# A decoder layer on one core: the dt columns computed with half of z, other PSUM banks for keys and queries, a finer VectorE list, and two more banks for the last scores

## The chip, the cores and the metric

The kernel runs on one core of one Trainium2 chip. The metric is the device time of one launch in microseconds (us), median of several runs. TensorE is called PE below, VectorE DVE, ScalarE ACT, GpSimd POOL.

## The reference, cut to what matters

```python
x = x + mamba2(layernorm(x))         # 8 sequences of 256 tokens, 256 wide
x = x + xattn(layernorm(x), ctx)     # 12 heads of 64 over 256 context rows
x = x + ffn(layernorm(x))            # ternary weights, 8-bit activations, inner width 1024

zxbcdt = x @ in_proj_w.T             # 512 z, 768 xBC, 8 dt columns
xBC = silu(conv4(xBC));  dt = softplus(dt + dt_bias)
S = exp(dt*A)*S + (xh*dt) B^T;  y = S C + D*xh        # 8 heads, over 256 tokens
y = rmsnorm(y * silu(z)) * norm_w @ out_proj_w.T

q = layernorm(layernorm(x) @ Wq); k = layernorm(kv @ Wk); v = kv @ Wv
out = softmax(q k^T / 8) v @ Wo + bo
h = relu(Qa(x) @ Qw(gate).T)**2 * (Qa(x) @ Qw(up).T);  y = Qa(h) @ Qw(down).T
```

## The kernel before

Tokens of one sequence (a "batch" below, 8 in all) lie in two tiles of 128 partitions. Nothing is tiled by a compiler: each engine has a list of named steps, written out in the tables `FIRST` (batch 0), `ORDER` (one turn of the loop) and `LAST` (the end), and `turns` issues them in that order. Steps wait for each other through semaphores that count per batch. In one turn PE works on the mixer of one batch (names with m), the keys, values and queries of the one before (k, q), its heads (h) and the output projection and feed-forward part of an older one (o, f). A suffix -1 in `ORDER` sets a step one turn back; @7 in `LAST` is batch 7.

PSUM has eight banks: `A0` to `A3` for mixer, values and feed-forward, `C0` to `C3` (bank4 to bank7; `bank45` is `C0` and `C1` together) for keys, queries and heads.

The steps that matter here:

- `m3` transposes the normalized x, ACT's `m4` copies it to `xnT`. `m5` (L649) multiplies `xnT` with the 8 dt columns of `w_in`, `mx0` to `mx5` (L637) with the 768 xBC columns, `m9a` and `m9b` (L657) with the 512 z columns, one token tile each. Softplus (`softplus_steps`) runs in sixteen small DVE instructions laid between the convolution's taps (`m7`, `m8`, `m10`, L1259), and its result `dta` (`m11`, L1247) releases POOL's `steps` (L525), which the decay products `m13d` (L674) wait for.
- `k5`, `k5b`, `q5`, `q5b` (L610) compute keys and queries, one token tile each; DVE takes their statistics (`wide_stats`, in `k6`, `k7`, `q6`, `q7`), POOL the inverse root, DVE the shift, ACT the normalization; `k9` and `q9` transpose them and `k10`, `k10c`, `q10`, `q10c` scale them out of three banks.
- `hs0` to `hs5` (L800) are the scores of two heads each, into `C0` and `C1`. DVE takes the maxima of both (`hx`, L1423), ACT the exponentials (`he0` to `he11`, L1080), PE transposes (`ht`, L815) into the one bank `C2`, ACT copies (`hc`, L1090), PE weighs the values (`hw`, L831). `hb` (L846) spreads the inverse sums, DVE multiplies them in (`hu0` to `hu2`, L1441), `o2a` and `o2b` (L856) project out.
- `o3`, `f0`, `f2` (L1450 to L1475) add, normalize and quantize; `f3` transposes; `f50` to `f53` (L885, two token tiles by two halves) are the gate and up products, each followed by relu and square on ACT and a product on DVE (L1496). `f6`, `f7` take the largest hidden value and a scale, `f9a`, `f9b` rescale, `f10a`, `f10b` (L1524) round, `f11a`, `f11b` (L897) transpose, `f12a`, `f12b` (L1530) copy, `f13a`, `f13b` (L907) multiply down, `f14` writes the output tile. `m5` of a later batch writes the bank that `f12a` reads.

Of the kernel before, what the change touches and what calls it, by code (L numbers as in the profile page):

```python
# [63 lines left out]
ROW, NROW = offsets(ROWS)  # L64


def decoder_layer(nc, x, ctx_in, cols_in, rows_in, in_proj_t, out_proj_t, wq_in, wk_in, wv_in, wo_in,
                  w_gate_t, w_up_t, w_down_t, out):
# [1513 lines left out]
```

## Time and profile before

| | |
|---|---|
| median of 3 runs | 695.03 us (694.98 to 696.15) |
| the profiled execution | 695.04 us |
| its span, first to last instruction | 693.0 us |
| PE busy | 628.7 us (91%) |
| DVE busy | 503.2 us (73%) |
| ACT busy | 406.4 us (59%) |
| POOL busy | 140.0 us (20%) |

Busy time counts what an engine executes; PE's matmuls overlap, so that the distance from one group's start to the next one's start is its cost, and not the duration printed. A fp32 matmul that is no transpose shows as two records.

### The profile page before, as it was taken

The numbers are of one execution on the slowest core, as the hardware profiler recorded it, in microseconds if no ns is written. First come the engines' busy times: TensorE is split into PE (matmuls) and PEld (weight loads), VectorE is DVE, ScalarE is ACT, GpSimd is POOL, SyncE is SP. The second block draws the span as 40 slices with busy tenths as digits, with TensorE's granted clock in tenths as the row PEclk, the third lists the DMA queues.
The fourth block names the chain that finished last, engine by engine and source line by source line (L and its number), as shares of the span: only waits on it lengthen the run. The fifth ranks groups of instructions, "written<-read, shape, count | busy, mean of one in ns | idle before, by whom it ended". The sixth has DMA issues, their size and how long they took to land.

```text
span 693.0 us, 10301 instructions
## 1 busy us (share of the span) xinstructions
PE 628.7 (91%) x3466; PEld 424.4 (61%) x3466; DVE 503.2 (73%) x1325; ACT 406.4 (59%) x1003; POOL 140.0 (20%) x142
## 2 busy tenths in 40 slices
PE   4996899989999999989999999989999999987854
PEld 3574567656775767656675666756675667654532
DVE  3977676779758877679858797588767897556545
ACT  1836585368827686277836587277844687148703
POOL 1431051212310052101501023200613022210000
PEclk9999999999999999999999999999999999999986
DMA  8600000001000000000000000000000000000000
GB/s 315 226 1 0 1 12 20 1 1 31 6 12 0 16 17 16 0 1 17 16 16 0 17 16 17 1 0 17 16 17 0 16 1 1 1 0 1 1 15 16
DMA packets 10851, 15.25 MB, mean 22 GB/s; under 512 B 688, under 2 KB 9264, under 8 KB 10800
## 3 DMA queue, kind: packets, MB, share of 16 engines
...
## 4 chain that ended last, share of the span: by engine, by line
PE 66%; DVE 19%; issue 9%; ACT 4%; POOL 2%; DMA 1%; SPq 0%; DVEq 0%; POOLq 0%; ACTq 0%
PE bank L800 7%; PE bank L610 6%; PE bank L831 6%; PE bank L815 6%; PE bank L856 5%; PE bank L637 5%; PE bank L657 4%; PE bank L733 4%; PE bank L674 4%; PE bank L706 4%; DVE hmax L1503 2%; PE bank L602 2%; PE bank L907 2%; DVE conv L1259 2%; DVE hid L1496 2%
## 5 line engine op out<-in xcount | busy, mean ns | idle before, releaser
L1080 ACT ACTIVATE pbuf<-bank,negmax 128x256 f32<-128x256 f32 x192 | 89.3, 478 | 14.9 <-DVE negmax L1423 14.1
L1423 DVE TENSOR_REDUCE negmax<-bank 128x4 f32<-128x1024 f32 x48 | 58.7, 1223 | 32.7 <-PE bank L800 31.9
L1090 ACT ACTIVATE pbuf<-bank 128x512 f32<-128x512 f32 x96 | 58.1, 605 | 26.1 <-PE bank L815 25.7
L1021 ACT ACTIVATE kn<-bank,k_shift,k_rstd 128x512 f32<-128x512 f32 x16 | 12.5, 778 | 94.4 <-DVE k_shift L1201 94.4
L1259 DVE SCALAR_TENSOR_TENSOR conv<-bank,cols,conv 128x255 f32<-128x255 f32 (+1 forms) x144 | 64.1, 468 | 3.0 <-ACT conv L951 2.6
L815 PEld LDWEIGHTS bank<-ident,pbuf 128*128 128x128 f32 x384 | 42.4, 142 | 34.0 <-issue 23.3
L815 PE MATMUL bank<-ident,pbuf 128*128 128x128 f32 x384 | 60.7, 281 | 2.6 <-ACT pbuf L1090 2.1
L800 PE MATMUL bank<-kT,qT 64*128 64x256 f32 x384 | 55.4, 407 | 3.5 <-ACT pbuf L1080 1.5
L525 POOL TENSOR_TENSOR steps<-upto,dta 128x1024 f32<-128x1024 f32 x16 | 30.7, 1932 | 134.3 <-DVE dta L1247 134.3
L637 PE MATMUL bank<-xnT,w_in 128*128 128x256 f32 x192 | 51.0, 411 | 1.1 <-DVE conv L1259 0.2
L831 PE MATMUL bank<-pbuf,vals 128*64 128x256 f32 x384 | 48.9, 388 | 0.6 <-ACT oT L1098 0.4
L800 PEld LDWEIGHTS bank<-kT,qT 64*128 64x128 f32 x384 | 34.3, 188 | 20.2 <-issue 15.5
L610 PE MATMUL bank<-w_q,xhT 128*128 128x512 f32 (+1 forms) x128 | 43.7, 487 | 2.1 <-issue 1.2
L637 PEld LDWEIGHTS bank<-xnT,w_in 128*128 128x128 f32 x192 | 36.6, 201 | 12.2 <-DVE conv L1259 3.0
L610 PE MATMUL bank<-w_k,cT 128*128 128x512 f32 (+1 forms) x128 | 43.8, 486 | 0.0
L856 PE MATMUL bank<-w_o,oT 128*128 128x256 f32 x192 | 43.3, 382 | 0.4 <-DVE oT L1441 0.4
L610 PE MATMUL bank<-w_v,cT 128*128 128x512 f32 (+1 forms) x128 | 43.0, 486 | 0.0
L1080 ACT ACTIVATION_READ_ACCUMULATOR pbuf<-bank,negmax 128x1 f32 x192 | 40.3, 210 | 0.0
L856 PEld LDWEIGHTS bank<-w_o,oT 128*128 128x128 f32 x192 | 35.8, 190 | 6.9 <-issue 2.3
L610 PEld LDWEIGHTS bank<-w_q,xhT 128*128 128x128 f32 x128 | 23.7, 190 | 19.6 <-issue 17.8
L545 POOL TENSOR_TENSOR xt<-xt,rows 128x512 f32<-128x512 f32 x16 | 29.2, 1828 | 29.2 <-DVE xdt L1318 29.2
L610 PEld LDWEIGHTS bank<-w_v,cT 128*128 128x128 f32 x128 | 24.4, 192 | 16.9 <-issue 15.3
...
## 6 DMA issues: line engine op xcount, KB each, us to landing
x_sb<-in_x SPq DMA_DIRECT2D x8, 256.0 KB, 2.7
c_sb<-in_ctx SPq DMA_DIRECT2D x8, 256.0 KB, 2.7
out<-y_out SPq DMA_DIRECT2D x8, 256.0 KB, 2.2
...
```

Source lines behind the costliest of these rows:

```text
L525: pool.tensor_tensor(steps[:, c, :, :], upto[:, None, :].to_broadcast([P, HEADS, P]), dta[:, c, :, None].to_broadcast([P, HEADS, P]), ALU. ...
L545: pool.tensor_tensor(xd[:, c, :].rearrange("p (h d) -> p h d", h=HEADS), xt[:, c, :].rearrange("p (h d) -> p h d", h=HEADS), rows[:, ROW[" ...
L610: last = pe.matmul(bank[:, 0:n1 - n0], xT[:, k, t * P:(t + 1) * P], w[:, k, n0:n1], start=(k == 0), stop=(k == ND - 1))
L637: last = pe.matmul(bank[:, 0:TOKENS], w_in[:, k, INNER + m * P:INNER + (m + 1) * P], xnT[:, k, :], start=(k == 0), stop=(k == ND - 1))
L800: last = pe.matmul((C0, C1)[i][:, t * TOKENS:(t + 1) * TOKENS], qT[p0:p0 + QDIM, p, t * P:(t + 1) * P], kT[p0:p0 + QDIM, p, :], start=True ...
L815: last = pe.transpose(C2[:, j * TOKENS + t * P:j * TOKENS + (t + 1) * P], prob[:, n % 2, t, j * P:(j + 1) * P], ident[:, :])
L831: last = pe.matmul(C3[QDIM * i:QDIM * (i + 1), c0:c0 + TOKENS], vals[:, j, QDIM * h:QDIM * (h + 1)], probT[:, h % 4, j, :], start=(j == 0) ...
L856: last = pe.matmul(C3[:, t * DIM:(t + 1) * DIM], oT[:, k, t * P:(t + 1) * P], w_o[:, k, :], start=(k == 0), stop=(k == NQ - 1))
L1080: last = act.activation(prob[:, n % 2, t, :], (C0, C1)[n % 2][:, t * TOKENS:(t + 1) * TOKENS], ACT.Exp, bias=negmax[:, n, t:t + 1], accum_ ...
L1090: act.activation(probT[:, n % 4, :, :], C2[:, :].rearrange("p (j t) -> p j t", j=NT), ACT.Copy).then_inc(probT_ready[0], 1)
L1259: dve.scalar_tensor_tensor(conv[:, m, back:TOKENS], (A2, A3, A0, A1, A2, A3)[m][:, 0:TOKENS - back], col("conv_w", m * TAPS + k), conv[:, ...
L1423: dve.tensor_reduce(negmax[:, 2 * p:2 * p + 2, :], C01[:, :, :].rearrange("p h (t j) -> p h t j", t=NT), op=ALU.max, axis=AX.X, negate=Tru ...
```

## The change

The weight columns are laid out on the host as 256 of z, 8 of dt, 256 of z, 768 of xBC. `m5` now computes 264 columns for each token tile, half of z and dt, into `A0` and `A1`; the other half of z is the new `m9`, 256 columns for each tile. ACT's `m10a`, `m10b` and DVE's `m11a`, `m11b` each take one half of z for both tiles. Keys, queries and their transposes lie in `C0`, `C1`, `C2` with `C3` for the last part and for the transposed x, where before they lay in `C1`, `C2`, `C3`, `C0`; the spread inverse sums lie in `C2`, `C3`, `A0`. The third bank of the transposed queries is scaled by ACT instead of DVE. DVE's `k7`, `q7`, `f6`, `f7` are each cut in two (`k6b`, `q6b`, `f6b`, `f7b` are the new parts), and the quantization chain has one link less before `f3` and two less behind it. The odd score pairs of batch 7 go to `A0` and `A1`. The ternary rounding of the up and down weights moves to turns 1 and 2. POOL's sum that releases the next load of x (`m3` on POOL) stands later in its list, behind the skip products of the turn. All order tables are new.

```diff
@@ m5, m9: dt's columns ride with half of z
-                    last = pe.matmul(A1[:, t * HEADS:(t + 1) * HEADS], xnT[:, k, t * P:(t + 1) * P],
-                                     w_in[:, k, INNER + XBC:IN_PROJ], start=(k == 0), stop=(k == ND - 1))
+                    last = pe.matmul((A0, A1)[t][:, 0:Z_HI], xnT[:, k, t * P:(t + 1) * P], w_in[:, k, Z_LO:Z_HI],
...
-        last = pe.matmul((A0, A1)[t][:, :], xnT[:, k, t * P:(t + 1) * P], w_in[:, k, 0:INNER],
+                pe.wait_ge(*at(taps, b, 6 + 5))
+                        last = pe.matmul(A0[:, t * HALF:(t + 1) * HALF], xnT[:, k, t * P:(t + 1) * P], w_in[:, k, Z_HI:XBC_AT],
@@ xbc (mx2, mx3)
-                    if m == 3:
+                    if m in (2, 3):
                         pe.wait_ge(*at(softplus, b, 1))
+                        pe.wait_ge(*at(z_ready, b, 1))
@@ k5, k5b
+                pe.wait_ge(*at(prob_ready, b))
+                project((C0, C1), cT, w_k, 0, k_psum)
+            def k5b(b):
                 if b >= 1:
-                    pe.wait_ge(*at(oT_ready, b - 1, 2))
-                project((C1, C2), cT, w_k, 0, k_psum)
+                    pe.wait_ge(*at(oT_ready, b - 1, 1))
                 pe.wait_ge(*at(x2_ready, b))
-                project((C3, C0), cT, w_k, 1, k_psum)
+                project((C2, C3), cT, w_k, 1, k_psum)
@@ scores
+                    else:
+                        if p >= 2:
+                            pe.wait_ge(*at(prob_ready, b, 2 * (p - 1)))
...
+        def score_banks(b, p):
+            return A01 if b == BATCH - 1 and p % 2 else C01
@@ f2, f2s
-                link(dve.tensor_scalar(fmax[:, :], fmax[:, :], EPS, None, ALU.max))
-                link(dve.reciprocal(finv[:, :], fmax[:, :]))
-                link(dve.tensor_scalar(finv[:, :], finv[:, :], 127.0, None, ALU.mult))
+                link(dve.tensor_scalar(step, fmax[:, :], EPS, 1.0 / 127.0, ALU.max, ALU.mult))
+                link(dve.reciprocal(finv[:, :], step))
@@ ORDER, dve
-                    "f52 f53 f7 f10a q6 f10b f12a q7 f12b q8 q10 m6 f14 hx0 m7").split(),
+                    "f6b f53 f7 f10a f7b q6 f12a q7 q6b f10b q8 f12b m6 m11a q10 f14 hx0 m7").split(),
@@ FIRST, dve
-            "dve": ("m0 m2 k0 m6 k2 m7 m8 mi0 mi1 m10 mi2 m11 mi3 m11a k6 mi4 mi5 m11b k7 m17a k8 m14 m15 w3 m17b "
+            "dve": ("m0 k0 m2 m6 k2 m11a m7 m8 mi0 mi1 mi2 m10 mi3 mi4 m11 m11b k6 k7 mi5 k6b m14 m15 m17a k8 w3 "
```

The first place is PE in a turn of the loop, from `f11a` (L897, `hbuf` is the rounded hidden tile) to the first scores (L800). Before:

```order
L897 MATMUL bank1<-identb,hbuf 128x128 x8
L897 MATMUL bank2<-identb,hbuf 128x128 x8
L649 MATMUL bank1<-w_in,xnT 128x8 x4
L907 MATMUL bank3<-q_down,hbuf 128x256 x8
L637 MATMUL bank2<-xnT,w_in 128x256 x2
L907 MATMUL bank3<-q_down,hbuf 128x256 x8
L602 MATMUL bank45<-ident,qbuf 128x128 x4
L602 MATMUL bank6<-ident,qbuf 128x128 x4
L602 MATMUL bank7<-ident,qbuf 128x128 x4
L800 MATMUL bank45<-kT,qT 128x256 x4
```

And now, where line numbers are those of the changed kernel (L926 transposes `hbuf`, L603 is `m3`, L660 `m5`, L936 the down product, L827 the scores):

```order
L926 MATMUL bank01<-identb,hbuf 128x128 x8
L603 MATMUL bank01<-ident,xn 128x128 x4
L660 MATMUL bank01<-w_in,xnT 128x264 x4
L926 MATMUL bank2<-identb,hbuf 128x128 x8
L936 MATMUL bank3<-q_down,hbuf 128x256 x8
L648 MATMUL bank2<-xnT,w_in 128x256 x2
L612 MATMUL bank45<-ident,qbuf 128x128 x8
L612 MATMUL bank6<-ident,qbuf 128x128 x4
L936 MATMUL bank3<-q_down,hbuf 128x256 x8
L827 MATMUL bank45<-kT,qT 128x256 x4
```

`m3` stands right ahead of `m5`, both stand between the two transposes of the hidden tile, and a down product stands ahead of the scores.

The second place is DVE in the same part of the turn, between the two products of the rounding: from `f10a` to `f12a`. Before (L1190 to L1196 are `q6`, L1524 `f10b`, L1530 `f12a`):

```order
L1524 TENSOR_SCALAR hbuf<-hid 128x1024
L1190 BN_STATS q_stats<-bank45 128x6
L1191 BN_STATS q_stats<-bank6 128x6
L1193 MEMSET hold 128x1
L1194 BN_AGGR q_mv<-q_stats 128x2
L1196 TENSOR_SCALAR q_var<-q_mv 128x1
L1524 TENSOR_SCALAR hbuf<-hid 128x1024
L1530 COPY hbuf<-bank1 128x8x128
```

And now (L1562 is `f10a`, L1538 to L1544 `f7b`, L1224 to L1230 `q6`, L1568 `f12a`):

```order
L1562 TENSOR_SCALAR hbuf<-hid 128x1024
L1538 TENSOR_SCALAR hclip<-hmax,fsize 128x1
L1540 RECIPROCAL hinv<-hclip 128x1
L1542 SCALAR_TENSOR_TENSOR hscale<-hinv,fsize 128x1
L1544 TENSOR_SCALAR hstep<-hclip,wmean 128x1
L1224 BN_STATS q_stats<-bank45 128x6
L1225 BN_STATS q_stats<-bank45 128x6
L1227 MEMSET hold 128x1
L1228 BN_AGGR q_mv<-q_stats 128x2
L1230 TENSOR_SCALAR q_var<-q_mv 128x1
L1568 COPY hbuf<-bank01 128x8x128
```

The scale of the second tile, `f7b`, now stands behind the first rounding, and the second rounding has moved behind `q7`.

The third place is PE at the end, batch 7's first scores. Before (L800 scores, L885 the feed-forward products of batch 6, L815 the transposes of the probabilities):

```order
L800 MATMUL bank45<-kT,qT 128x256 x4
L885 MATMUL bank1<-q_gate,fqT 128x512 x2
L885 MATMUL bank2<-q_up,fqT 128x512 x2
L885 MATMUL bank3<-q_gate,fqT 128x512 x2
L885 MATMUL bank0<-q_up,fqT 128x512 x2
L815 MATMUL bank6<-ident,pbuf 128x128 x4
L800 MATMUL bank45<-kT,qT 128x256 x4
L815 MATMUL bank6<-ident,pbuf 128x128 x4
L885 MATMUL bank1<-q_gate,fqT 128x512 x2
L885 MATMUL bank2<-q_up,fqT 128x512 x2
L800 MATMUL bank45<-kT,qT 128x256 x4
L815 MATMUL bank6<-ident,pbuf 128x128 x8
```

And now (L827 scores, L926 the hidden tile, L842 the transposes, L856 the weighted values):

```order
L827 MATMUL bank45<-kT,qT 128x256 x4
L926 MATMUL bank01<-identb,hbuf 128x128 x8
L842 MATMUL bank6<-ident,pbuf 128x128 x4
L827 MATMUL bank01<-kT,qT 128x256 x4
L842 MATMUL bank6<-ident,pbuf 128x128 x4
L827 MATMUL bank45<-kT,qT 128x256 x4
L856 MATMUL bank7<-pbuf,vals 64x256 x4
L842 MATMUL bank6<-ident,pbuf 128x128 x4
L827 MATMUL bank01<-kT,qT 128x256 x4
L842 MATMUL bank6<-ident,pbuf 128x128 x4
```

The feed-forward products of batch 6 stand ahead of the scores now, and every second pair of scores goes to banks 0 and 1.

## Rows read from the trace of the kernel before

**Rows 1.** The page: busy time, and the PE clock in 40 slices.
```profile
PE 628.7 (91%) x3466; PEld 424.4 (61%) x3466; DVE 503.2 (73%) x1325; ACT 406.4 (59%) x1003; POOL 140.0 (20%) x142
...
PEclk9999999999999999999999999999999999999986
```

**Rows 2.** Busy time by stretch, the end: busy us (xinstructions) of PE, PEld, DVE, ACT, POOL; clock, DMA.
```profile
620.00:693.00 73.00, 48.20 (x297) 29.28 (x295) 38.42 (x85) 36.71 (x91) 1.24 (x2) 0.88 0.02 8
```

**Rows 3.** Timeline of PE, end of batch 4's heads: start, us, what [idle before].
```profile
440.25 2.74 PE L610 MATMUL bank<-w_k,cT 128*128 128x512 f32 x8
442.83 1.89 PE L733 MATMUL bank<-w_out,ygT 128*128 128x256 f32 x8
444.56 2.74 PE L610 MATMUL bank<-w_k,cT 128*128 128x512 f32 x8
```

**Rows 4.** Timeline of PE, the turn that follows.
```profile
466.52 0.62 PE L897 MATMUL bank<-identb,hbuf 128*128 128x128 bf16 x8 [0.86 <-DVE hbuf L1524]
467.21 1.03 PE L649 MATMUL bank<-w_in,xnT 128*128 128x8 f32 x8
468.10 1.03 PE L907 MATMUL bank<-q_down,hbuf 128*128 128x256 bf16 x8
...
472.69 1.14 PE L800 MATMUL bank<-kT,qT 64*128 64x256 f32 x8 [0.21 <-DVE qT L1407]
...
480.75 3.60 PE L657 MATMUL bank<-w_in,xnT 128*128 128x512 f32 x8
484.19 0.60 PE L815 MATMUL bank<-ident,pbuf 128*128 128x128 f32 x4
...
489.09 1.88 PE L674 MATMUL bank<-steps,after 128*128 128x512 f32 x4
...
519.19 2.74 PE L610 MATMUL bank<-w_k,cT 128*128 128x512 f32 x8
```

**Rows 5.** Timeline of DVE in the same turn.
```profile
466.38 0.68 DVE L1530 COPY hbuf<-bank 128x1024 bf16<-128x1024 bf16 x1
...
467.05 0.69 DVE L1190 BATCH_NORM_STATS2 q_stats<-bank 128x6 f32<-128x512 f32 x1
...
468.42 0.68 DVE L1530 COPY hbuf<-bank 128x1024 bf16<-128x1024 bf16 x1
...
473.89 1.23 DVE L1423 TENSOR_REDUCE negmax<-bank 128x4 f32<-128x1024 f32 x1
...
485.25 0.17 DVE L1247 TENSOR_TENSOR dta<-dt,negA 128x16 f32<-128x16 f32 x1
```

**Rows 6.** Timeline of POOL, the step matrices of that turn.
```profile
485.50 3.75 POOL L525 TENSOR_TENSOR steps<-upto,dta 128x1024 f32<-128x1024 f32 x2 [16.38 <-DVE dta L1247]
```

**Rows 7.** Groups of instructions: busy us, mean ns | idle before, releaser.
```profile
L1080 ACT ACTIVATE pbuf<-bank,negmax 128x256 f32<-128x256 f32 x192 | 89.3, 478 | 14.9 <-DVE negmax L1423 14.1
...
L1471 DVE TENSOR_SCALAR finv<-finv 128x2 f32<-128x2 f32 x8 | 1.4, 170 | 0.3
```

**Rows 8.** DMA issues of the page: KB each, us to landing.
```profile
x_sb<-in_x SPq DMA_DIRECT2D x8, 256.0 KB, 2.7
```

**Rows 9.** Timeline of PE, batch 0's dt product.
```profile
11.08 1.85 PE L649 MATMUL bank<-w_in,xnT 128*128 128x8 f32 x8 [0.84 <-ACT xnT L965]
```

**Rows 10.** Timeline of DVE, batch 0's context statistics.
```profile
9.59 0.75 DVE L1171 BATCH_NORM_STATS2 c_stats<-c_sb 128x6 f32<-128x256 f32 x2 [0.54 <-DMA c_sb<-in_ctx]
```

**Rows 11.** Timeline of PE, batch 6's last products to batch 7's output projection.
```profile
601.53 5.32 PE L610 MATMUL bank<-w_k,cT 128*128 128x512 f32 x16
...
624.23 1.13 PE L800 MATMUL bank<-kT,qT 64*128 64x256 f32 x8
...
647.49 1.13 PE L800 MATMUL bank<-kT,qT 64*128 64x256 f32 x8
...
656.01 1.13 PE L846 MATMUL bank<-qbuf,spread 32*128 32x512 f32 x6 [0.79 <-ACT oT L1098]
...
659.22 5.42 PE L856 MATMUL bank<-w_o,oT 128*128 128x256 f32 x24 [0.22 <-DVE oT L1441]
```

More of the change, by code:

```diff
@@ L222, in decoder_layer @@
         y_out = sb("y_out", [P, NT, DIM])
-        A0, A1, A2, A3 = [pb(f"bank{i}") for i in range(4)]
+        A01 = ctx.enter_context(nc.psum_tensor("bank01", [P, 2, BANK], F32))
+        A0, A1 = A01[:, 0, :], A01[:, 1, :]
+        A2, A3 = [pb(f"bank{i}") for i in range(2, 4)]
         C01 = ctx.enter_context(nc.psum_tensor("bank45", [P, 2, BANK], F32))
@@ L369, in decoder_layer @@
         ORDER = {
[3 rows of a table removed]
-                   "mx4 mx5 hs1 ht1 m9a m9b ht2 hs2 ht3 m12 hw0 hw1 ht4 m13d").split(),
[4 rows of a table removed]
-                    "f52 f53 k10c f9a f9b m4 q7 q8").split(),
[3 rows of a table removed]
-                    "f52 f53 f7 f10a q6 f10b f12a q7 f12b q8 q10 m6 f14 hx0 m7").split(),
[3 rows of a table added]
+                   "q5b f11a m3 m5 f11b f13a mx0 q9 f13b hs0 mx1 mx2 mx3 ht0 mx4 mx5 hs1 ht1").split(),
[4 rows of a table added]
+                    "k12b k10 k10c f50 f51 q4 f52 f53 f9a f9b m4 q7").split(),
[3 rows of a table added]
+                    "f6b f53 f7 f10a f7b q6 f12a q7 q6b f10b q8 f12b m6 m11a q10 f14 hx0 m7").split(),
             "pool": ("m18b-11 q7-17 k7-13 m12-12 m18-18 q6-16 m18a-13 q2-12 q1-15 m3-7 k6-10 f1-9 m11-7 k1-17 "
@@ L596, in turn_wide @@
             def turn_wide(src, done):
-                for g, bank in enumerate((C1, C2, C3)):
+                for g, bank in enumerate((C0, C1, C2)):
                     for i in range(2):
@@ L617, in w3 @@
                 pe.wait_ge(*at(kn_ready, 0, NT))
-                pe.matmul(C0[:, 0:3], ones[:, :], wabs[:, :], start=True, stop=True).then_inc(s_wtot, 1)
+                pe.matmul(C3[:, 0:3], ones[:, :], wabs[:, :], start=True, stop=True).then_inc(s_wtot, 1)
             def m3(b):
@@ L636, in step @@
                     for k in range(ND):
-                        last = pe.matmul(bank[:, 0:TOKENS], w_in[:, k, INNER + m * P:INNER + (m + 1) * P], xnT[:, k, :],
+                        last = pe.matmul(bank[:, 0:TOKENS], w_in[:, k, XBC_AT + m * P:XBC_AT + (m + 1) * P], xnT[:, k, :],
                                          start=(k == 0), stop=(k == ND - 1))
@@ L799, in step @@
                             p0 = QDIM * i
-                            last = pe.matmul((C0, C1)[i][:, t * TOKENS:(t + 1) * TOKENS],
+                            last = pe.matmul(banks[:, i, t * TOKENS:(t + 1) * TOKENS],
                                              qT[p0:p0 + QDIM, p, t * P:(t + 1) * P], kT[p0:p0 + QDIM, p, :], start=True, stop=True)
@@ L843, in hb @@
                 pe.wait_ge(*at(o_copied, b, GROUPS))
-                for g, bank in enumerate((C1, C2, C3)):
+                if b < BATCH - 1:
+                    pe.wait_ge(*at(yoff_read, b + 1, 1))
+                else:
+                    pe.wait_ge(*at(hid_ready, b))
+                for g, bank in enumerate((C2, C3, A0)):
                     rows_g = slice(32 * g, 32 * (g + 1))
@@ L914, in _ @@
             turns(pe, ORDER["pe"], FIRST["pe"], LAST["pe"], {
-                "w3": w3, "m3": m3, "m5": m5, **{f"mx{m}": xbc(m) for m in range(NX)}, "m9a": gates(0), "m9b": gates(1), "m12": m12,
+                "w3": w3, "m3": m3, "m5": m5, **{f"mx{m}": xbc(m) for m in range(NX)}, "m9": m9, "m12": m12,
                 "m13": m13, "m13d": m13d, "m14": m14, "m15a": turn_inputs(0), "m15b": turn_inputs(1), "m18a": mix_states(0),
@@ L1126, in _ @@
                 "k8": k8, "k10": k10, "k10c": k10c, "k12a": copy_values(0), "k12b": copy_values(1), "q4": q4, "q7": q7, "q8": q8,
-                "q10": q10, **heads, **{f"f5{u}": squares(u) for u in range(2 * NT)}, "f9a": rescale(0), "f9b": rescale(1)})
+                "q10": q10, "q10c": q10c, **heads, **{f"f5{u}": squares(u) for u in range(2 * NT)}, "f9a": rescale(0), "f9b": rescale(1)})
         @block.vector
@@ L1453, in f0 @@
                 norm_stats(b, [at(x2_ready, b, 1)] * NT, x2, f_stats, f_mv, f_var, f_norm, 5)
-            step, step2, step3, hsize = (fsize[:, i, :] for i in range(4))
+            step, step2, hsize = (fsize[:, i, :] for i in range(3))
             def f2(b):
@@ L1516, in f6, with f6b, f7b @@
                 hidden_size(b, 0)
+            def f6b(b):
+                hidden_step(b, 0)
             def f7(b):
                 hidden_size(b, 1)
+            def f7b(b):
+                hidden_step(b, 1)
             def round_hidden(t):
@@ L1547, in _ @@
                 "m19b": add_skip(1), "m20a": m20a, "m20b": m20b, "m20c": m20c, "m20d": m20d, "m22": m22, "m24": m24, "k0": k0, "k2": k2,
-                "k6": k6, "k7": k7, "k8": k8, "k10": k10, "q0": q0, "q2": q2, "q6": q6, "q7": q7, "q8": q8, "q10": q10,
-                "q10c": q10c, **heads, "o3": o3, "f0": f0, "f2": f2, "f2s": f2s, "f4": f4,
-                **{f"f5{u}": hidden(u) for u in range(2 * NT)}, "f6": f6, "f7": f7, "f10a": round_hidden(0), "f10b": round_hidden(1),
+                "k6": k6, "k6b": k6b, "k7": k7, "k8": k8, "k10": k10, "q0": q0, "q2": q2, "q6": q6, "q6b": q6b, "q7": q7, "q8": q8, "q10": q10, **heads, "o3": o3, "f0": f0, "f2": f2, "f2s": f2s, "f4": f4,
+                **{f"f5{u}": hidden(u) for u in range(2 * NT)}, "f6": f6, "f6b": f6b, "f7": f7, "f7b": f7b, "f10a": round_hidden(0), "f10b": round_hidden(1),
                 "f12a": copy_hidden(0), "f12b": copy_hidden(1), "f14": f14})
```

146 lines of the change are left out of this document (80 added, 66 removed), and 66 rows, old and new, of tables (LAST, ORDER).

## The prediction

> **What bounds the kernel now.** I read the page first: PE is busy 628.7 of 693.0 us, DVE 503.2, ACT 406.4, and PE's clock is at its upper level (2.4 GHz) but for the last slices [rows 1]. The reader is to see one saturated engine. The busy time by stretch shows where it is not saturated: in the last 73 us PE is busy 48.2 us [rows 2], since nothing of a later batch is left to fill its waits. Then I read PE's timeline over one turn. The end of `o2b` (the start of `k5`) lies at 440.25 and again at 519.19, so a turn takes 78.94 us, of which 32.44 us run to the first scores at 472.69 and 46.50 us from there on [rows 3, 4]. The marked waits in these rows are 0.86 us ahead of `f11b` and 0.21 us ahead of `hs0` [rows 4]. So in the turns the time is PE's work with a few waits for DVE; at the end it is a chain from engine to engine.
>
> **The dt columns.** `m5` costs 0.89 us now (467.21 to 468.10) and `m9a` with `m9b` 3.44 us (480.75 to 484.19) [rows 4]: with 8 columns a matmul costs what its weight load costs. Four matmuls of 256 columns cost 1.73 us (442.83 to 444.56) [rows 3]. The new `m9` is four of these, 1.73 us; the new `m5` has 264 columns, 1.73 x 264/256 = 1.78 us. Together 3.51 us instead of 4.33: 0.82 us less per batch, 6.6 us over eight, if no wait comes in. That is the work that goes; the rest is what the waits make of it. ACT and DVE handle as many elements of z as before, so their halves cost nothing new.
>
> **A turn, from `o2b` to the first scores.** I followed the two lists by hand with the durations of the trace. What gets better: the quantization chain ahead of `f3` is one link of 0.17 us shorter [rows 7]; the wait ahead of `f11b` falls from 0.86 to about 0.4 us, because `m3` and the longer `m5` now lie ahead of it; the 0.21 us ahead of `hs0` go, because a down product lies between `q9` and the scores. What gets worse: `m5` writes the bank that `f12a` reads, and `f12a` now stands behind `f10a`, `f7b` and `q6`. A wide statistics step takes 1.37 us (467.05 to 468.42) and `f12a` 0.68 us [rows 5]; PE reaches `m5` about 1.0 us after `q5b`, DVE is through `f12a` about 2.1 us after it, a new wait of 1.1 us. Before, `m5` waited only some tenths for the same copy (466.38 plus 0.68, `m5` at 467.21) [rows 4, 5]. I take 0.3 us less for all of it; the bounds are 1.3 us less (no wait at `m5`) and 1.0 more (`f11b`'s wait stays).
>
> **From the first scores to `o2b`.** `dta` starts 12.56 us after `hs0` (472.69 to 485.25), and the maxima, the taps and softplus fill DVE from 473.89 on [rows 4, 5]; one more silu now lies ahead of it, 12.8 us. POOL needs half of 3.75 us for the first step matrix [rows 6], so `m13d` can't start before 15.0 us after `hs0`. It stands at 16.4 us now (489.09) [rows 4]; with 1.71 us less of `m9` and one transpose group of 0.5 us behind instead of ahead, PE gets there after 14.2 us and waits 0.8 us. At the end of the stretch `o2a` waits 0.45 us for `hu0` to `hu2`, as only `m23b` lies between. Half a microsecond of small waits in the old order goes. Together 0.7 us more; the bounds are 0 and 1.7 (all that `m9` saves). Per turn: 0.82 less, 0.3 less, 0.7 more, about 0.44 us less, six times 2.6 us.
>
> **What costs nothing.** The rounding of the up and down weights goes to DVE's and ACT's idle stretch around `o2b`; without that cover it would cost about 2.5 us twice. `k5` no longer waits for the `hu` steps. The next x is released later by a few microseconds, and its load takes 2.7 us [rows 8] where `m0` follows some ten microseconds on. `q10c` on ACT takes one microsecond from DVE and lies ahead of nothing until `he0`, which waits for the maxima anyway.
>
> **The start.** `k0` now stands ahead of `m2` and waits for the context, 9.59 us [rows 10], so that `m3` starts 2.4 us later. `m5` has 264 columns there while PE is at 1.2 GHz: 1.85 us now against 1.03 in the turn [rows 4, 9], then about 3.6. Against these 4 us stand DVE's waits ahead of the first taps, `m11a` done within them, two weight roundings gone from ahead of `q6`, and `k11b` moved from behind `q9` to ahead of `q3`, 2.6 us of PE work that then fills a wait. I take 0.3 us less, with bounds of 2 less and 4 more. The clock at batch 0 is the lower level after a long wait of PE, by the durations in these rows. The Trainium skill (TensorE: Matmul & The Clock Gate, What's actually happening) says that the gate sets the clock by how busy PE has been. By that rule the later start keeps batch 0 longer at 1.2 GHz, which speaks against the new order; the start would then cost the upper bound, and the sum would be 693.1.
>
> **The end.** From batch 6's heads to its `o2b` I take 0.7 us less: a turn's second half, with `k5` drawn ahead into the wait of the spread sums. From there to batch 7's `o2a` it is 57.69 us (601.53 to 659.22), 22.70 to the first scores and 34.99 behind them [rows 11]. Ahead of the scores `m23b` comes in (1.73), `k5` is out (2.58), the four gate and up products of batch 6 come in (about 3.5) and about 0.6 us of waits: 26.0. Behind them a pair of scores takes 4.65 us now ((647.49 - 624.23)/5) [rows 11], because the same two banks go through PE, DVE and ACT in turn. With two pairs of banks it is ACT and the single transpose bank: four exponentials at 0.48 us apart from the accumulator reads [rows 7], two copies and their hand-overs, by the list 3.5 us. Five times 1.15 is 5.7 us; half a microsecond comes back at `f11a` and `f12a`, which the second pair waits for: 29.7. Sum 55.7, 2.0 us less. The last chain loses 0.2 us (the link) and about 0.4 (`f11b` no longer behind `f13a`), 0.6 us.
>
> **The sum** is made against the profiled execution, 695.04 us, its span of 693.0 and 2.0 around it; that is the median of the runs, 695.03. 0.3 + 2.6 + 0.7 + 2.0 + 0.6 = 6.2 us less: 688.8 us.
>
> **Rivals.** (1) The new waits don't come, since DVE reaches `f12a` and `dta` as early as PE needs them: 7 x 0.82 for the batches behind the first, 7 x 0.3, the start 0.3 and 3.5 at the end: 11.6 less, 683.4. For it: DVE is busy 503 of 693 us; against: it has no gap in the stretches named. (2) The saved work returns as waiting everywhere, `m13d` paying all of the 1.71 us (1.0 more in each of six turns, 6.0), and the end alone is left: 694.8, no change. (3) Slower, by one mechanism: `m5` behind `f12a`. If `f12a` comes one statistics step later than I have it, `m5`, and with it softplus, the taps and the first scores, move 1.4 us in each of seven batches, 9.6 us: 698.4. It decides from 0.9 us of additional wait in each turn. For it: DVE's list between 466 and 474 is full; against: the order shows only `q6` ahead of it.
>
> **How the numbers follow.** A measurement of this kernel tells about 0.2% (1.4 us) from no change. The forecast has 0.50, rival 1 0.22, rival 2 0.12, rival 3 0.16. The range reaches from rival 1's time to just above rival 2's: 683.5 to 695.0. Of the forecast a tenth falls into no change, and of rival 2 a quarter each to either side: faster 0.74, within 0.2% 0.11, slower 0.15.
>
> **What would show it.** In the profile of the changed kernel: `m5` and `m9` cost 1.8 and 1.7 us; a wait of about 1 us ahead of `m5` for the copy of the hidden tile, and one below 1 us ahead of `m13d` for `steps`; none ahead of `hs0`; turns of 78.5 us; batch 7's scores 3.5 us apart; the first `m3` at about 11.6 us. The prediction is wrong if turns are shorter than 77.9 us (rival 1), as long as before (rival 2), or if the start comes more than 2 us later.

## The result and the profile after

The changed kernel takes 693.37 us (median of 20 runs, 688.52 to 695.08) against 694.66 (20 runs, 694.1 to 696.2): the ratio is 0.9964, 95% interval 0.9952 to 0.9976. It is faster, by 1.3 us between the medians and by 2.5 us (0.36%) by the ratio, where I forecast 6.2 us. The new kernel's runs also spread over 6.6 us, the old one's over 2.1. They lie in two groups: 6 runs from 688.52 to 690.71 us and 14 from 692.69 to 695.08, with nothing between. The profiled execution, 693.59 us, is one of the long group.

The page of the changed kernel, engine busy times and PE's clock in 40 slices:

```profile
PE 625.5 (90%) x3466; PEld 427.3 (62%) x3466; DVE 496.5 (72%) x1285; ACT 415.2 (60%) x1019; POOL 138.7 (20%) x142
...
PEclk9999699999999999999999999999999999998987
```

PE does 3 us less, DVE 7 us less. Against [rows 1] there are two new marks: a 6 in the fifth slice, and an 8 in the slice from 622 to 640 us, where batch 7's scores begin (the last slice has a 7 for a 6). PE's timeline of the start (start, us, what, idle time before it and its releaser):

```profile
11.96 1.09 PE L603 MATMUL bank<-ident,xn 128*128 128x128 f32 x4 [11.96 <-DVE xn L1217]
13.88 3.86 PE L660 MATMUL bank<-w_in,xnT 128*128 128x264 f32 x8 [0.84 <-ACT xnT L994]
17.53 4.46 PE L648 MATMUL bank<-xnT,w_in 128*128 128x256 f32 x16
...
59.59 5.40 PE L620 MATMUL bank<-w_q,xhT 128*128 128x512 f32 x16 [1.16 <-issue]
68.64 2.82 PE L612 MATMUL bank<-ident,qbuf 128*128 128x128 f32 x12 [3.65 <-ACT qbuf L1053]
73.82 1.12 PE L603 MATMUL bank<-ident,xn 128*128 128x128 f32 x4 [2.36 <-DVE xn L1217]
75.71 3.86 PE L660 MATMUL bank<-w_in,xnT 128*128 128x264 f32 x8 [0.78 <-ACT xnT L994]
79.36 1.68 PE L648 MATMUL bank<-xnT,w_in 128*128 128x256 f32 x4
80.97 1.14 PE L827 MATMUL bank<-kT,qT 64*128 64x256 f32 x8
```

`m5` costs 3.65 us in batch 0 (answering to [rows 9]) and again in batch 1 (75.71 to 79.36), behind three waits. The first scores of batch 0 lie at 80.97 us. The kernel before, in the same place:

```profile
12.78 4.56 PE L637 MATMUL bank<-xnT,w_in 128*128 128x256 f32 x12
...
55.71 5.40 PE L610 MATMUL bank<-w_q,xhT 128*128 128x512 f32 x16 [1.16 <-issue]
...
71.63 0.66 PE L593 MATMUL bank<-ident,xn 128*128 128x128 f32 x4 [1.46 <-DVE xn L1183]
73.06 1.03 PE L649 MATMUL bank<-w_in,xnT 128*128 128x8 f32 x8 [0.78 <-ACT xnT L965]
73.95 1.73 PE L637 MATMUL bank<-xnT,w_in 128*128 128x256 f32 x4
75.61 1.65 PE L800 MATMUL bank<-kT,qT 64*128 64x256 f32 x6
```

Its `m5` took 0.89 us there and its scores began 5.36 us earlier. The busy time by stretch (PE, PEld, DVE, ACT, POOL, clock, DMA) puts a clock beside it:

```profile
60.00:70.00 10.00, 6.35 (x23) 4.02 (x22) 3.30 (x13) 3.76 (x5) 1.10 (x2) 0.85 0.00 0
70.00:80.00 10.00, 6.87 (x21) 5.18 (x20) 6.38 (x20) 5.96 (x10) 0.69 (x1) 0.50 0.00 0
```

The two lines are the changed kernel's. 0.50 is the lower level, 1.2 GHz, over the whole stretch; the kernel before has 0.83 there. (Between 10 and 20 us the column reads 1.00 while `m5` takes as long as here; there the durations are what to go by.) A turn, to be laid beside [rows 3, 4]:

```profile
466.38 2.02 PE L660 MATMUL bank<-w_in,xnT 128*128 128x264 f32 x8 [0.83 <-DVE hbuf L1568]
468.33 0.62 PE L926 MATMUL bank<-identb,hbuf 128*128 128x128 bf16 x8
...
472.98 1.13 PE L827 MATMUL bank<-kT,qT 64*128 64x256 f32 x8
...
480.99 1.89 PE L668 MATMUL bank<-w_in,xnT 128*128 128x256 f32 x8
482.82 1.08 PE L856 MATMUL bank<-pbuf,vals 128*64 128x256 f32 x8
...
487.96 1.98 PE L684 MATMUL bank<-steps,after 128*128 128x512 f32 x4
...
515.07 5.20 PE L885 MATMUL bank<-w_o,oT 128*128 128x256 f32 x23 [0.16 <-DVE oT L1476]
...
520.32 5.32 PE L620 MATMUL bank<-w_k,cT 128*128 128x512 f32 x16
```

From one first scores to the next it is 78.40 us in each of the six turns. And the end, beside [rows 11]:

```profile
626.25 1.13 PE L827 MATMUL bank<-kT,qT 64*128 64x256 f32 x8 [0.77 <-ACT qT L1069]
629.40 0.61 PE L926 MATMUL bank<-identb,hbuf 128*128 128x128 bf16 x8 [2.02 <-DVE hbuf L1562]
...
630.99 2.08 PE L827 MATMUL bank<-kT,qT 64*128 64x256 f32 x8 [0.43 <-DVE hbuf L1568]
...
634.04 2.08 PE L827 MATMUL bank<-kT,qT 64*128 64x256 f32 x8
...
658.34 1.97 PE L885 MATMUL bank<-w_o,oT 128*128 128x256 f32 x8 [1.11 <-DVE oT L1476]
...
671.62 1.06 PE L914 MATMUL bank<-q_up,fqT 128*128 128x512 bf16 x2
672.47 1.06 PE L914 MATMUL bank<-q_gate,fqT 128*128 128x512 bf16 x2
...
682.52 2.13 PE L926 MATMUL bank<-identb,hbuf 128*128 128x128 bf16 x16 [5.02 <-DVE hbuf L1562]
```

`f11a` waits 2.02 us, and the two score pairs behind it take 2.01 us each, from start to start, instead of 1.07: they run at 1.2 GHz.

The whole difference of the two profiled executions, stretch by stretch: first scores of batch 0 5.36 us later; six turns from there 5.59 less (476.00 to 470.41); batch 6's heads to its `o2b` 0.40 less (49.92 to 49.52); from there to batch 7's `o2a` 0.25 less (57.69 to 57.44); from there to the end 0.62 less (33.78 to 33.16). Sum 1.5 less, the spans' 693.0 to 691.5.

### The profile page after: what moved, and what is told of

It is laid out like the page before. It is cut to its first block, busy times and chain, and to the rows that moved or that the text cites. A ratio compares the mean times of both kernels' runs of the same rounds, so it can differ in the third digit from the quotient of the medians.

```text
span 691.5 us, 10277 instructions
## 1 busy us (share of the span) xinstructions
PE 625.5 (90%) x3466; PEld 427.3 (62%) x3466; DVE 496.5 (72%) x1285; ACT 415.2 (60%) x1019; POOL 138.7 (20%) x142
## 4 chain that ended last, share of the span: by engine, by line
PE 43%; issue 29%; DVE 15%; ACT 6%; POOL 5%; DMA 1%; SPq 0%; POOLq 0%; DVEq 0%; ACTq 0%
PE bank L620 7%; PE bank L885 5%; PE bank L842 4%; PE bank L684 4%; PE bank L716 4%; PE bank L856 4%; PE bank L827 3%; PE bank L743 3%; POOL steps L535 2%; ACT kT L1069 2%; POOL q_rstd L522 1%; DVE hmax L1533 1%; ACT relu L1143 1%; DVE hid L1526 1%; ACT relu L1141 1%
## 5 line engine op out<-in xcount | busy, mean ns | idle before, releaser
L842 PE MATMUL bank<-ident,pbuf 128*128 128x128 f32 x384 | 61.9, 284 | 1.9 <-ACT pbuf L1124 1.6
L842 PEld LDWEIGHTS bank<-ident,pbuf 128*128 128x128 f32 x384 | 41.9, 143 | 31.4 <-issue 26.3
L535 POOL TENSOR_TENSOR steps<-upto,dta 128x1024 f32<-128x1024 f32 x16 | 31.3, 1970 | 142.0 <-DVE dta L1281 142.0
L827 PE MATMUL bank<-kT,qT 64*128 64x256 f32 x384 | 56.3, 413 | 1.5 <-ACT qT L1069 0.8
L856 PE MATMUL bank<-pbuf,vals 128*64 128x256 f32 x384 | 49.4, 391 | 1.3 <-ACT pbuf L1124 1.3
L648 PE MATMUL bank<-xnT,w_in 128*128 128x256 f32 x192 | 48.9, 399 | 1.0 <-DVE conv L1293 0.2
L827 PEld LDWEIGHTS bank<-kT,qT 64*128 64x128 f32 x384 | 34.2, 191 | 19.6 <-issue 11.3
L885 PE MATMUL bank<-w_o,oT 128*128 128x256 f32 x192 | 43.3, 382 | 2.1 <-DVE oT L1476 2.1
L885 PEld LDWEIGHTS bank<-w_o,oT 128*128 128x128 f32 x192 | 35.8, 190 | 9.2 <-issue 4.6
L522 POOL TENSOR_TENSOR q_rstd<-q_var,minus_half 128x1 f32<-128x1 f32 x16 | 11.5, 716 | 125.1 <-DVE q_var L1230 125.1
L856 PEld LDWEIGHTS bank<-pbuf,vals 128*64 128x64 f32 x384 | 24.7, 137 | 17.4 <-issue 6.5
```

Of the source, the lines that this page charges most:

```text
L535: pool.tensor_tensor(steps[:, c, :, :], upto[:, None, :].to_broadcast([P, HEADS, P]), dta[:, c, :, None].to_broadcast([P, HEADS, P]), ALU. ...
L648: last = pe.matmul(bank[:, 0:TOKENS], w_in[:, k, XBC_AT + m * P:XBC_AT + (m + 1) * P], xnT[:, k, :], start=(k == 0), stop=(k == ND - 1))
L827: last = pe.matmul(banks[:, i, t * TOKENS:(t + 1) * TOKENS], qT[p0:p0 + QDIM, p, t * P:(t + 1) * P], kT[p0:p0 + QDIM, p, :], start=True, s ...
L842: last = pe.transpose(C2[:, j * TOKENS + t * P:j * TOKENS + (t + 1) * P], prob[:, n % 2, t, j * P:(j + 1) * P], ident[:, :])
L856: last = pe.matmul(C3[QDIM * i:QDIM * (i + 1), c0:c0 + TOKENS], vals[:, j, QDIM * h:QDIM * (h + 1)], probT[:, h % 4, j, :], start=(j == 0) ...
L885: last = pe.matmul(C3[:, t * DIM:(t + 1) * DIM], oT[:, k, t * P:(t + 1) * P], w_o[:, k, :], start=(k == 0), stop=(k == NQ - 1))
```

## The experiments

This table holds the marks of every kernel's profiled execution. Times are us: first scores of batch 0; from batch 7's first scores to its `o2a`; from there to the end of the span; the median of the runs; the ratio to the kernel before, run on the same chip, with its 95% interval.

| kernel | scores 0 | to `o2a` 7 | to the end | median | ratio |
|---|---|---|---|---|---|
| before | 75.61 | 34.99 | 33.78 | 694.66 | |
| changed | 80.97 | 32.09 | 33.16 | 693.37 | 0.9964 (0.9952-0.9976) |
| again | 80.84 | 32.12 | 33.18 | 693.42 | 0.9968 (0.9953-0.9982) |
| m2_first | 76.21 | 30.87 | 32.16 | 686.58 | 0.9890 (0.9871-0.9909) |
| k11b_back | 80.54 | 30.98 | 33.22 | 692.59 | 0.9968 (0.9956-0.9979) |
| both_back | 78.73 | 31.03 | 33.26 | 690.60 | 0.9935 (0.9923-0.9947) |
| f10a_early | 75.90 | 32.10 | 33.17 | 688.51 | 0.9902 (0.9887-0.9918) |
| end_apart | 76.10 | 30.85 | 32.88 | 688.96 | 0.9913 (0.9896-0.9931) |
| f12a_first | 77.94 | 32.63 | 33.21 | 693.49 | 0.9991 (0.9974-1.0008) |
| one_pair | 76.72 | 42.64 | 33.13 | 699.49 | 1.0070 (1.0054-1.0085) |
| start_ahead | 67.65 | 32.68 | 33.25 | 686.58 | 0.9876 (0.9859-0.9892) |
| warm_end | 77.20 | 32.26 | 29.77 | 686.59 | 0.9866 (0.9845-0.9887) |
| warm_head | 76.71 | 29.92 | 32.33 | 686.75 | 0.9887 (0.9872-0.9902) |
| warm_head_after | 79.13 | 29.92 | 32.27 | 689.90 | 0.9921 (0.9908-0.9934) |
| start_ahead2 | 67.68 | 32.73 | 33.16 | 681.53 | 0.9800 (0.9786-0.9813) |
| all_three | 68.15 | 29.91 | 29.73 | 677.71 | 0.9746 (0.9732-0.9759) |

The turns are 78.39 to 78.42 us in every kernel but the one before and f12a_first (79.37), apart from the first turn of start_ahead (83.92), of start_ahead2 and all_three (80.46) and of warm_end (78.50). A mark belongs to one execution, and this is not always a typical one: f12a_first's took 697.42 us, start_ahead2's 683.48.

### The start

**again** is the changed kernel once more.

> The changed kernel itself, as a base for the runs beside it and for a second look at its start. Its 20 runs lie in two groups, 688.5 to 690.7 us at a mean granted clock of 0.982 and 692.7 to 695.1 us at 0.975 to 0.980. Theory A (the clock in the start decides: batch 1's m5 at 1.2 GHz after PE's waits at 65 to 75 us): a profile of a short run shows m5 of batch 1 at about 1.8 us instead of 3.65 and the first scores of batch 0 earlier by 2 us or more. Theory B (the end decides: the two score pairs of batch 7 at 1.2 GHz): the first scores lie at 81 us in both kinds, and the difference is behind 620 us. If this profile falls in the long group again, it must show the same 81 us.

Its profile fell among the long runs: 80.84 us, as both theories then want, and so it tells nothing between them. Its 8 runs are grouped as before, 7 from 692.44 to 693.92 us and one at 689.37.

**m2_first**: one edit of `FIRST`, DVE.

```diff
-m0 k0 m2 m6
+m0 m2 k0 m6
```

> One edit: on DVE, m2 of batch 0 stands ahead of k0 again, so that xn no longer waits for the context load. Theory A (the start pays 2.4 us for that wait and the rest elsewhere): the first m3 at 9.2 us instead of 11.96, m5 still 3.6 us, and the time 2.0 to 2.8 us less than the changed kernel's. Rival (what comes early waits later, for the context's own chain that k0 begins, so the first scores stay at 81 us): less than 0.5 us.

The median fell by 6.8 us, more than the wait itself:

```profile
8.83 1.09 PE L603 MATMUL bank<-ident,xn 128*128 128x128 f32 x4 [8.83 <-DVE xn L1217]
...
14.31 3.94 PE L648 MATMUL bank<-xnT,w_in 128*128 128x256 f32 x16
...
71.21 3.86 PE L660 MATMUL bank<-w_in,xnT 128*128 128x264 f32 x8 [0.78 <-ACT xnT L994]
74.86 1.42 PE L648 MATMUL bank<-xnT,w_in 128*128 128x256 f32 x4
```

`m3` is 3.1 us earlier, the first scores 4.76, and 2.2 us more lie in the end (30.87 and 32.16 against 32.09 and 33.16), where no instruction was moved. Batch 1's `m5` still takes 3.65 us. But the 6.8 us are not all the edit's. m2_first has the two groups too, five runs from 686.21 to 687.54 us and one at 690.58. On the same chip the changed kernel has 689.37 in the short group and 692.44 to 693.92 in the long one. Short against short and long against long, the edit is worth 1.8 to 3.3 us, about what the theory had; the rest of the 6.8 is that five of six runs were short and not one of eight. Whether the edit makes short runs likelier, these counts don't show.

The groups go with the granted clock (0.981 to 0.982 in the five, 0.975 in the one), and what it does is seen where the instructions are the same. f12a_first has this list in the start too, and its first xBC products begin within 0.01 us of m2_first's:

```profile
14.32 4.58 PE L648 MATMUL bank<-xnT,w_in 128*128 128x256 f32 x16
```

They take 4.41 us from start to the next group's start and not 3.78, and its first scores lie at 77.94 us and not 76.21. Over the kernels with `m2` first and all else in the start unchanged this mark lies between 75.90 and 77.94, with the changed kernel's start between 79.13 and 80.97.

**k11b_back** and **both_back**: `k11b` behind `q9` again in `FIRST`, PE; the second with m2_first's edit too.

```diff
-m23b k11b q3 q5 q5b q9
+m23b q3 q5 q5b q9 k11b
```

> One edit: on PE, k11b of batch 0 stands behind q9 again, as before the change. Theory A: q9 starts 2.6 us earlier, k11b's 2.6 us fill the wait of 2.36 us ahead of batch 1's m3, and with PE busy there batch 1's m5 is at 2.4 GHz again, 1.8 instead of 3.65 us: first scores of batch 0 3 to 4.5 us earlier, 689.5 us or less. Rival (the clock of that stretch is set by the waits further back, which stay): 2.4 us less at most, with m5 still at 3.6 us.

> Both edits together: m2 ahead of k0, k11b behind q9. Theory A: the first scores of batch 0 at 75.5 to 76.5 us, where the kernel before has 75.6, and the whole 5 us less than the changed kernel: 688 to 689 us, in every run, without the two groups. Rival (m5's 264 columns at 1.2 GHz are the cost by themselves): 1.8 us in each of batches 0 and 1 remain, 690 to 691 us.

`m5` did come back to 1.85 us, but the time did not (k11b_back's timeline):

```profile
56.93 1.12 PE L603 MATMUL bank<-ident,xh 128*128 128x128 f32 x4 [3.96 <-DVE xh L1217]
59.20 6.97 PE L620 MATMUL bank<-w_q,xhT 128*128 128x512 f32 x16 [1.16 <-issue]
...
77.73 2.02 PE L660 MATMUL bank<-w_in,xnT 128*128 128x264 f32 x8 [0.78 <-ACT xnT L994]
79.58 1.03 PE L648 MATMUL bank<-xnT,w_in 128*128 128x256 f32 x4
```

Without `k11b` ahead of it, `q3` waits 3.96 us, and now the query products behind it are slow, 6.97 us instead of 5.40. Moving the filler moved the wait and the low clock from one product to another. On the changed kernel it gave 0.4 us at the first scores, beside m2_first it cost 2.5 (78.73 against 76.21); 78.73 lies 0.8 us above the latest of that list's marks. Theory A was right on `m5` and wrong on the time. both_back's 690.6 us is the rival's number, but not for the rival's reason, since batch 1's `m5` is fast in it (1.86 us).

**start_ahead** (with `m2` first): batch 1's norm and `m5` into the waits that are there. `turns` takes steps of a later batch in `FIRST`.

```diff
 pe
-q5 q5b q9
+q5 q5b m3@1 m5@1 q9
 act
-w7 q7 q8 q10 k12a k12b q10c
+w7 k12a k12b q7 m4@1 q8 q10 q10c
 dve
-q2 q6 q6b
+q2 m0@1 m2@1 q6 q6b
 pool
-q2 q1 q6
+q2 q1 m1@1 q6
```

> Base is the run with m2 first (686.6 us, first scores at 76.2 us). Batch 1's norm (m0, m2 on DVE, m1 on POOL) stands in the idle 4.7 us ahead of batch 0's query statistics, the copies k12a, k12b ahead of q7 on ACT, and m3, m5 of batch 1 ahead of q9 on PE, so that they fill q9's wait of 3.65 us. Theory (the start is a chain of waits in which PE idles, and the idle time brings m5 down to 1.2 GHz): the 2.62 us ahead of m3 and the 0.78 ahead of m5 go, m5 takes 1.9 us instead of 3.65, the first scores come 5.5 to 7 us earlier, at 69 to 70.5 us, and the time is 5 to 7 us less, 680 to 681.5. Rival (what is pulled ahead delays the query chain by as much as it saves, or the taps behind it have nothing earlier to work on): 2 us less or no gain.

```profile
63.32 2.02 PE L663 MATMUL bank<-w_in,xnT 128*128 128x264 f32 x8 [1.21 <-ACT xnT L997]
...
67.65 1.14 PE L830 MATMUL bank<-kT,qT 64*128 64x256 f32 x8
...
74.02 3.64 PE L651 MATMUL bank<-xnT,w_in 128*128 128x256 f32 x8 [4.17 <-DVE zgate L1330]
```

The first scores came 8.6 us earlier than with m2 first, and 4.17 us were lost at once: the rounding of the up weights stands ahead of z's gate on DVE and ACT. The median is m2_first's again. **start_ahead2** moves it beside that of the down weights.

```diff
 dve
-q2 m2 w5 f2s
+q2 m2 f2s
-m24-1 w6-1
+m24-1 w5-1 w6-1
 act
-w8-1 q8-1
+q8-1
-k4 w9-1
+k4 w8-1 w9-1
```

> start_ahead, with the rounding of the up weights (w5, w8), which there delayed z's first half by 4.2 us, moved one turn on, beside the rounding of the down weights around o2b. Theory (the start is a chain: norm of batch 1, m5, gate, taps): mx2 waits about 1 us instead of 4.17, batch 0's o2a at 110.5 to 111.5 us instead of 115.3, where the kernel before has 117.8 and the changed one 123.1; 2 us at most are lost to the roundings in the next turn; the time 681 to 683.5. Rival (the first turn is bound elsewhere, by DVE's taps and maxima): o2a at 114 us or later, 685 or more.

`mx2` waits 0.21 us, batch 0's `o2a` lies at 110.63 us where the changed kernel has 123.07, and the median is 681.53. The waits of the start could be filled.

### The turn

**f12a_first**: in `ORDER`, DVE.

```diff
-f7b q6 f12a q7
+f7b f12a q6 q7
```

> Base is the run with m2 first. One more edit: in DVE's turn f12a stands ahead of q6, so that m5's 0.83 us wait for the copy could go. Theory by my prediction (f12a alone holds m5): turns 0.5 to 0.8 us shorter, 78.41 to about 77.7, the time 4 us less. Rival (ACT's copy of xnT ends at 466.18 us and m5 starts at 466.38, so the copy holds m5 just as long, and q6 is now 0.7 us later for q9): m5 no more than 0.1 us earlier, turns 0 to 0.6 us longer.

```profile
467.13 2.02 PE L660 MATMUL bank<-w_in,xnT 128*128 128x264 f32 x8 [0.73 <-ACT xnT L994]
470.15 0.62 PE L926 MATMUL bank<-identb,hbuf 128*128 128x128 bf16 x8 [1.00 <-DVE hbuf L1562]
```

The copy is out of the way, and `m5` now waits 0.73 us for ACT's `xnT`; `f11b` behind it waits 1.00 us, and a turn takes 79.37 us. In the changed kernel the two copies end within 0.05 us of each other (DVE's at 466.23 us, ACT's at 466.18), and the profile names the last.

### The end

**one_pair**: all score pairs of batch 7 in `C0`, `C1`, `hs3` behind `ht3`.

```diff
-            return A01 if b == BATCH - 1 and p % 2 else C01
+            return C01
```

> Base is the run with m2 first. The two more banks undone: all score pairs of batch 7 go to C0 and C1 (the fourth pair stands behind the transposes of head 3, since with one pair of banks it can only run there). Theory by my prediction (the banks are worth 1.15 us per pair): last scores 4.4 to 4.7 us apart, from the first scores to o2a 34 us or more instead of 30.9, 3 us or more slower. Rival (the list, not the banks, sets most of the pace, since every pair but the second, third and fourth stands behind the transposes of the pair before anyway): less than 1.5 us slower.

The pairs are 6.07 us apart ((652.40 - 622.03)/5), 11.8 us are lost in the stretch, 13 in the median. In the new list, which has little other work between the pairs, the two banks are worth more than the 5.7 us that I gave them. Part of that is clock: three pairs of scores take 2.01 us in this run and one in m2_first's.

```profile
632.40 2.08 PE L824 MATMUL bank<-kT,qT 64*128 64x256 f32 x8 [2.51 <-ACT pbuf L1111]
```

**f10a_early**: `f10a` of batch 6 ahead of batch 7's first maxima.

```diff
-hx0@7 f10a@6 f12a@6
+f10a@6 hx0@7 f12a@6
```

> Base is the run with m2 first (686.6 us). One more edit: in DVE's list of the end, f10a of batch 6 stands ahead of hx0 of batch 7. Theory (the end lost its gain to f11a, which waits 2.02 us for f10a behind the maxima, and to the score pair behind it at 1.2 GHz): the wait falls to about 0.8 us, the second pair of scores comes 1 us earlier and at 2.4 GHz, from the first scores to o2a 29.5 to 30 us instead of 30.9, the time 1.0 to 1.5 us less. Rival (the exponentials on ACT bound the stretch, and hx0 comes 0.7 us later for them): no change within 0.5 us, or 0.5 us more.

```profile
623.21 0.61 PE L926 MATMUL bank<-identb,hbuf 128*128 128x128 bf16 x8 [0.84 <-DVE hbuf L1562]
625.30 1.12 PE L842 MATMUL bank<-ident,pbuf 128*128 128x128 f32 x4 [1.49 <-ACT pbuf L1114]
```

The wait fell as expected, and 1.49 us came up one step on, behind the exponentials. PE idles 2.33 us in the two waits instead of 2.02 in one, the second pair of scores comes 5.12 us behind the first instead of 4.75, and the third pair takes 2.01 us like the second, where m2_first has 1.07. The median is 1.9 us higher, but the intervals of the two ratios overlap; shown is only that nothing was gained. **end_apart** gives the last chain its old order (`f10a` ahead of `f7`, `f13a` between the transposes).

> Base is the run with m2 first. One more edit, the last chain as before the change: on DVE f10a of batch 7 ahead of f7 and f7b, f12a ahead of f10b, on PE f13a between the two transposes. Theory (the 5.03 us wait of PE ahead of f11a is a loss of the change): f11a, f12a and f13a fit into that wait, only f11b, f12b and f13b are left behind it, 1.2 to 2 us less. Rival (f7's chain, delayed by f10a's 0.7 us, is the longest: f10b and all behind it come 0.7 us later, and PE at 1.2 GHz gains nothing): between 0.3 us less and 0.7 us more.

32.88 us to the end against 32.16, the median 2.4 us higher with overlapping intervals: no gain, and the runs spread too far (687.13 to 691.1) to tell the rival's mechanism.

**warm_head**, **warm_head_after** and **warm_end** leave the lists alone and give PE products that nobody reads, in its waits: 2 of 512 columns ahead of batch 6's `f11a` (with m2 first, and in the changed kernel itself), or 6 ahead of batch 7's `f3` and 5 ahead of its `f11a`.

```diff
+            def filler(bank, n, waits=None):
...
+                    for i in range(n):
+                        pe.matmul(bank[:, :], ones[:, :], w_in[:, i % 2, 0:BANK], start=True, stop=True)
```

> Base is the run with m2 first. PE does 2 products of 512 columns that nobody reads between batch 7's first scores and f11a of batch 6, in its 2.02 us wait for f10a. Theory (that wait brings the second and third pair of scores down to 1.2 GHz, and this is what makes runs of one list of instructions differ there): hs1 and hs2 take 1.07 us each, from the first scores to o2a 29.8 to 30.0 us instead of 30.9, 1.0 us less, and the spread of the runs shrinks. Rival (the clock falls for the waits ahead of the first scores): no change within 0.3 us, hs1 still 2.08 us.

> The changed kernel itself with the two products that nobody reads between batch 7's first scores and f11a of batch 6 (its 2.02 us wait). Theory (my term for the end failed by the clock that this wait costs): hs1 and hs2 take 1.07 us each instead of 2.01, from the first scores of batch 7 to o2a 29.9 us as in the run with m2 first, instead of 32.1; the time 1.5 to 2.2 us less than the changed kernel's, about 691.5. Rival (in the changed kernel the clock falls for waits further back): 32 us again and 693.4.

> Base is the run with m2 first. PE does products that nobody reads, 6 of 512 columns ahead of f3 of batch 7 (it waits 5.9 us there) and 5 ahead of its f11a (5.0 us). Theory (the end's products at 1.2 GHz are the price of these waits): the first three gate and up products at 0.43 us instead of 0.86, f11a to f13b in 3 us instead of 5.3, the time 2 to 3 us less. Rival (the clock in the end is not on the path, ACT and DVE are, or it falls for another reason): within 0.5 us.

The changed kernel with the two products:

```profile
625.58 1.98 PE L946 MATMUL bank<-w_in,ones 128*128 128x512 f32 x4
627.66 0.61 PE L926 MATMUL bank<-identb,hbuf 128*128 128x128 bf16 x8
...
629.25 1.13 PE L827 MATMUL bank<-kT,qT 64*128 64x256 f32 x8 [0.54 <-DVE hbuf L1576]
...
630.91 1.13 PE L827 MATMUL bank<-kT,qT 64*128 64x256 f32 x8
```

Both pairs take 1.07 us, and the stretch 29.92 us instead of 32.09: 2.2 us for two useless products, against an execution of the long group. In warm_head they gave the 0.95 us expected against m2_first's short one, while its median stayed at m2_first's. Here the median is 3.5 us lower; the rest is in the start (79.13 instead of 80.97) and the end (32.27 instead of 33.16), where no instruction was moved. All five runs (688.76 to 690.85) lie where the short group of the changed kernel lies, so the 3.5 us are in part the group, and the 2.2 are an upper figure. warm_end took 2.4 us off the last stretch:

```profile
667.18 0.61 PE L914 MATMUL bank<-q_gate,fqT 128*128 128x512 bf16 x2 [0.52 <-DVE fqT L1527]
667.63 0.59 PE L914 MATMUL bank<-q_up,fqT 128*128 128x512 bf16 x2
```

That is 0.45 us from one product to the next where the changed kernel needs 0.85 (671.62 to 672.47). Its median equals m2_first's, and its profiled run lost 1.0 us in the start and 1.4 at the scores. **all_three** is start_ahead2 with both sets of products.

> start_ahead2 with the unread products in the wait ahead of batch 6's f11a and in the two long waits of the end. Theory: a further 1 us from the scores and 2.4 us from the end, 678.5 to 680.5, with the smallest spread of all kernels, as PE's clock no longer falls from 80 us on. Rival (the gains share one cause, the phase of the clock, and don't add): within 1.5 us of start_ahead2.

```profile
PEclk9999999999999999999999999999999999999999
```

677.71 us, 2.5% under the kernel before, and the smallest spread, 677.51 to 678.12 over four runs. It is 3.8 us under start_ahead2 on the same chip, where 3.4 was the sum of the two gains: they add up.

## Why the prediction was wrong

**The failed step is the start**, forecast as 0.3 us less (bounds 2 less and 4 more) and measured as 5.36 more. The two costs in its sum were nearly right: `m3` starts 2.81 us later (2.4) and batch 0's `m5` takes 3.65 us instead of 1.70 (1.95 more, where I had 1.75), so the first xBC products come 4.75 us later (17.53 against 12.78). What failed is what I set against them, 4.45 us. Up to the query products 0.87 comes back (59.59 against 55.71 is 3.88). The two roundings give nothing, since DVE then waits 4.72 us for PE's `q5` ahead of the query statistics. From there to batch 1's `m3`, where `k11b`'s 2.6 us of PE work is gone, another 1.69 comes back (73.82 against 71.63 is 2.19). That is 2.56 us instead of 4.45. And one cost has no term in the sum: batch 1's `m5`. I had a price for it in a turn only, 1.78 us. Behind waits of 3.65, 2.36 and 0.78 us it takes 3.65, 2.76 more than the old one, and the wait between `m3` and `m5` is 0.46 longer; less 0.05 in the xBC products behind, 2.19 grows to 5.36.

m2_first splits off `k0`'s place. Its own two marks are 4.76 us apart from the changed kernel's, but they come from different groups. The marks of short executions are 2.92 us apart (79.13 in warm_head_after, 76.21), so about 2.9 us is `k0`'s. The other 1.8 us is what two executions of one list differ by: 0.36 us in the landing of the context, the rest mostly in groups that run at the lower clock in one and not in the other.

The Trainium skill (TensorE: Matmul & The Clock Gate, What's actually happening) says that the throttled clock is the default and activity releases it. The trace agrees: 3.65 us for batch 0's `m5`, nearly PE's first work, 0.50 in the stretch with the long waits, and 1.85 us for `m5` in k11b_back, where `k11b` lies ahead of it. That a later start keeps batch 0 longer at 1.2 GHz did not show: the xBC products behind `m5` take 3.77 to 4.72 us in the kernels that have `m2` first and 3.78 to 4.56 in those that start later. The sum by that rule, 693.1 us, came nearer than mine, but by luck: the turns gave 3.0 us more than forecast and the end 1.8 less.

**The end's term** was 2.0 less and measured 0.25. To the first scores 26.0 was forecast, 25.35 measured; behind them 29.7 and 32.09, the pairs 3.96 us apart instead of 3.5. With the clock held up the changed kernel needs 29.92 and has its pairs 3.53 us apart ((642.16 - 624.51)/5): the list and its waits were right, the clock behind `f11a`'s wait was left out. Batch 6's heads to its `o2b` gave 0.40 of 0.7 us, the last chain 0.62 of 0.6.

**The turn** was right: 78.5 forecast, 78.40 measured, and in its halves too. With the second half of `m23b` (1.73 us) counted where it now stands, ahead of `o2b`, I had 31.3 us to the first scores and 47.2 behind them, and 31.06 and 47.34 were measured. `m5` takes 1.95 us (1.78) and `m9` 1.83 (1.73), slightly more than the estimates. The wait ahead of `m5` is 0.83 (1.1), shared with ACT's copy, which I hadn't named; none ahead of `m13d`, where I had 0.8, since PE itself came there only 14.98 us behind `hs0` and not after 14.2; 0.16 ahead of `o2a` (0.45). The gain over six turns is 5.6 us, not 2.6, because two of the old kernel's turns were longer than 78.94 (79.87 and 80.38), which I hadn't looked up. The two misses of opposite sign cover each other in part.

**Rivals.** Rival 1 (no new waits) and rival 2 (all returned) gave turns of 77.9 and 78.94, neither seen. Rival 3 (`m5` behind `f12a`) did not happen: the wait was 0.83 us, below the 1.1 of the forecast. Two sums in the prediction don't come out: seven times 1.4 is 9.8 us and not 9.6, and the chances as divided there give faster 0.70, within 0.2% 0.11 and slower 0.19, not 0.74, 0.11 and 0.15. "The start comes more than 2 us later" was the condition that I gave for being wrong, and it did.

What stays open: which of the runs of one list fall into the shorter times. With no instruction moved, the stretch from batch 7's first scores to its `o2a` takes 30.85 to 32.73 us in ten kernels that have the same list there, and the last one 32.16 to 33.26; shown is only that with the waits filled the first takes 29.91 or 29.92 in all three kernels that have the products there.
